# A decoder layer in one launch: down layer computed with tokens on the partitions, three decode buffers, a reordered first chunk

## The chip, the cores and the metric

One Trainium2 chip, all 8 cores. Cores 2b and 2b+1 hold batch element b: both compute attention and the small quantised block for all its 512 tokens, and in the feed-forward network each takes its own 256. The cores exchange nothing. The metric is the device time in microseconds of the slowest core. Engines by the profile's names: PE (TensorE; PEld is its weight load), DVE (VectorE), ACT (ScalarE), POOL (GpSimd), SP (the queue that issues the DMAs).

## The reference, cut to what matters

```python
# attention, 16 heads of 32, in chunks of 128 tokens, with a state kv carried on
q, k, v = x @ Wq, x @ Wk, x @ Wv;  q, k = rotary(q), rotary(k)
inter  = (q * q_decay) @ kv
intra  = ((q @ k.T) * dmask) @ v
kv     = r_C * kv + (k * k_decay).T @ v
x = layernorm(x + rms_norm(inter + intra, rms_w) @ Wo)
# quantised block: two int8-like linears, weights w = fside[512,512], v = ctx[512,256]
x = layernorm(x + expert(x, w, v))
# feed-forward, 4-bit weights with one fp16 scale per 128 inputs and output
gate, up = split(x @ dequant(gate_up_packed, gate_up_scales).T)   # 2 x 1408
h = silu(gate) * up
y = h @ dequant(down_packed, down_scales).T                       # 512 from 1408
x = layernorm(x + y / sqrt(mean(y * y) + 1e-6))
```

## The kernel before, in words

Every engine has one program, written out by hand; they meet at semaphores. PSUM is eight banks of 512 fp32 columns. `psum_order` lists all uses of banks in order and gives each use its turn; `start_use` on PE waits until the turn before on the same bank has been drained, so two uses of one bank are a dependence too. Scores of head group j=1 (`s1`) and the attention output (`attn`) share bank 1 in chunks 0 to 2: the attention product cannot start before the `s1` scores have been masked out of the bank.

**Attention.** There are NC = 4 chunks (n = 0 to 3). In `chunk(n)` PE computes, in this order: the q and k projections of chunk n+1 (`project`; 12 products of 128x512 each, in split precision hi/lo, line 1343), the scores of chunk n (L1412), the state sums (`kv`, L1424), half of the v projection of n+1, the inter part of attention (L1440, needs `s1` drained and the state), the intra part (L1447, needs all four masked score banks), the other half of v, the transposes of x of chunk n+2 (L1301), the output projection y (L1462 with `o_hi`, then L1468 with `o_lo`), between them one product that sums squares (L1398, needs POOL's `sq`), and the transposes of the rotated q and k of chunk n+1 (`turned`, L1390). POOL rotates q and k (L686 to L689) and scales k by its decay (L695). DVE, strictly in its program's order: residual and variance of chunk n-1, the masks (`masked`, L886, four of 128x512), the state, the normalisation of n-1 (L859), `attention_lo` (L891), `x_lo` (L798), `queries_decayed` (L878).

**Packed weights.** The 4-bit weights come as words `gu_words` and `dn_words`. DVE decodes them in three batches b (0 and 1 gate/up, 2 down) into fp8 patterns: `decode_values` (L812, L813), `decode_signs` (L817, L818), `join_signs` (L823). There are two `values` buffers; batch 2 reuses that of batch 0. PE turns the decoded values tile by tile (`weight_tile`, four matmuls of 128x128, L1356) into banks 6 and 7, and ACT copies them out (L463). 33 such tiles are strewn over the program by `BESIDE`, whose keys are places such as (1, 0): chunk 1, before the scores. `w` (1 MB, weights of the quantised block) lies over the packed words and is loaded in two halves after batches 1 and 2 are decoded; its column maxima (`w_max`) are transposed by PE (L1373) and reduced by DVE (L867). `column_ratios` (L831 to L837) prepares the scales of all 4-bit weights on DVE.

**Feed-forward.** Tiles `it` = 0 to 10 of 128 hidden features. For each, gate and up are sums over four k; PE adds a k (two products of 128x256 fp16, L1647), then ACT (L620) or DVE (L1192) multiplies the bank in place by the ratio of this scale to the next, and so on; after the last, ACT makes silu (L627) and DVE h (L1199). DVE splits h into `h_hi` (L1208), POOL into `h_lo` (L768). The down product holds a 128x128 tile of `dn` as the weights and streams h (256 tokens), so the output has its features on the partitions: per it and half of the features four products (L1631) in bank 4 or 5, then DVE (L1216) or ACT (L636) multiplies the half in place by ratio columns. After it = 9 the sums go to `yT`, it = 10 is summed apart, `join_down` adds both (L1226), PE transposes the result back (L1668) into `out0`, `out1`, and ACT squares it (L652). `ffn_order` interleaves: its come in groups (0,1,2), (3,4), ... (9,10); the downs of a group are done from the second round of the next group on, one after each round.

**The end.** From y_sq on: the root, z = y/rms + x2 (L1273), variance, root, scaling and two stores, for two token blocks c = 0, 1.

## Time and profile before

| | before |
|---|---|
| median of 3 runs | 174.15 us (173.87 to 174.77) |
| profiled execution, its own time | 173.02 us |
| its span, first to last instruction, slowest core (5) | 171.2 us |
| granted clock of the eight cores, mean | 0.979 to 0.986 |
| busy in the span: PE, DVE, ACT, POOL | 87%, 74%, 60%, 37% |

Points in time in the text are us from the span's start. The attention chunks run from 16 to about 86, the quantised block to 128, the feed-forward products to 161, the end to 171. A PE matmul row is longer than its pitch, because the ends of pipelined matmuls overlap; the merged rows of the chain of waits ("x8", "x24") give the pitch, and the text takes those.

### The profile page before, as it was taken

Reading aid. Unit: us, or ns where it says so; the run is one execution under the profiler, and the core shown is the slowest. Engines: PE = TensorE matmul, PEld = TensorE weight load, DVE = VectorE, ACT = ScalarE, POOL = GpSimd, SP = SyncE. Lnnn points to the kernel's source line nnn. Section 1 sums busy time; section 2 is a strip of 40 time slices with the busy share of each in tenths; the row PEclk is TensorE's granted clock in tenths of the full one; section 3 lists DMA queues with packets and bytes.
Section 4 is the critical chain, followed back from the end, with each engine's and each line's share of the span. In section 5 each row is a group of like instructions: output and inputs, shape, how many; then the busy total and the mean of one; then the engine's idle time right before and its main releaser. Section 6 shows DMA issues by size and latency. Waiting matters only on the chain.

```text
span 171.2 us, 3571 instructions; the slowest of 8 cores (170.0 to 171.2 us)
## 1 busy us (share of the span) xinstructions
PE 149.7 (87%) x1324; PEld 109.8 (64%) x1324; DVE 126.2 (74%) x264; ACT 103.1 (60%) x214; POOL 63.7 (37%) x97
## 2 busy tenths in 40 slices
PE   7999999689999999985896988988779999999800
PEld 2458788468878888865684555455347688888600
DVE  0074499518897709999998887797779899988663
ACT  3074676143426443420367897798789987887952
POOL 1000999931943074250465961620300431331000
PEclk9999999999999999999999999999999999999985
DMA  5999994000000301203000000000000000000003
GB/s 127 256 312 295 310 324 182 0 4 0 2 8 0 126 0 48 78 0 126 0 0 4 0 0 0 0 6 0 0 0 4 0 0 6 0 0 4 0 0 123
DMA packets 2608, 10.03 MB, mean 59 GB/s; under 512 B 672, under 2 KB 672, under 8 KB 1952
## 3 DMA queue, kind: packets, MB, share of 16 engines
q1 hardware_dynamic: 2592, 9.81, 18.0%
q8 instruction: 11, 0.18, 0.4%
q14 instruction: 5, 0.04, 0.1%
HBM read 9.29 MB, written 0.52 MB: 57 GB/s over the span
## 4 chain that ended last, share of the span: by engine, by line
PE 43%; DVE 27%; POOL 10%; ACT 8%; DMA 5%; issue 5%; SPq 0%; DVEq 0%; ACTq 0%; POOLq 0%
PE ps L1647 9%; PE ps L1343 8%; DMA raw<-in_wq 5%; PE ps L1631 5%; DVE masked L886 4%; POOL rot L686 3%; POOL w L740 2%; PE ps L1518 2%; PE ps L1560 2%; PE ps L1447 2%; PE ps L1468 2%; DVE values L823 2%; ACT q2T L549 1%; PE ps L1412 1%; PE ps L1356 1%
## 5 line engine op out<-in xcount | busy, mean ns | idle before, releaser
L686 POOL TENSOR_TENSOR rot<-qkv,tab 128x128 f32<-128x128 f32 x32 | 18.0, 593 | 28.4 <-ACT qkv L457 28.4
L620 ACT ACTIVATE ps<-ps,ratio_cols 128x256 f32<-128x256 f32 x49 | 19.2, 452 | 3.3 <-PE ps L1647 3.0
L1647 PE MATMUL ps<-x2T_hi,gu 128*128 128x256 f16 x88 | 20.4, 275 | 0.2 <-ACT x2T_hi L611 0.2
L1647 PE MATMUL ps<-x2T_lo,gu 128*128 128x256 f16 x88 | 20.2, 273 | 0.0
L768 POOL TENSOR_TENSOR h_lo<-h,h_hi 128x256 fp32r<-128x256 f32 x10 | 7.6, 775 | 27.1 <-DVE h_hi L1208 27.1
L1343 PE MATMUL ps<-wqkv_hi,xT_hi 128*128 128x512 f32 x40 | 16.5, 413 | 0.0
L1343 PE MATMUL ps<-wqkv_lo,xT_hi 128*128 128x512 f32 x40 | 15.9, 398 | 0.0
L1343 PE MATMUL ps<-wqkv_hi,xT_lo 128*128 128x512 f32 x40 | 14.7, 391 | 0.0
L1535 PE MATMUL ps<-ident 128*128 128x512 f16 x57 | 14.4, 379 | 0.0
L463 ACT ACTIVATE gu<-ps 128x512 f16<-128x512 f32 x22 | 12.2, 598 | 3.3 <-PE ps L1356 3.3
L886 DVE TENSOR_TENSOR masked<-ps,mask 128x512 f32<-128x512 f32 x16 | 9.9, 679 | 5.5 <-PE ps L1412 5.5
L457 ACT ACTIVATE qkv<-ps 128x512 f32<-128x512 f32 x12 | 7.2, 597 | 10.5 <-PE ps L1343 10.1
L1356 PE MATMUL ps<-ident,values 128*128 128x128 f16 x132 | 11.3, 220 | 2.1 <-ACT dn L463 1.3
L791 DVE TENSOR_TENSOR wqkv_lo<-raw,wqkv_hi 128x512 fp32r<-128x512 f32 x12 | 8.9, 793 | 5.4 <-ACT wqkv_hi L439 5.4
L485 ACT ACTIVATE o_hi<-ps 128x512 fp32r<-128x512 f32 x4 | 2.4, 599 | 16.9 <-PE ps L1447 16.9
L1356 PEld LDWEIGHTS ps<-ident,values 128*128 128x128 fp8e4 x132 | 8.1, 98 | 5.5 <-ACT dn L463 2.8
L1216 DVE TENSOR_TENSOR ps<-ps,ratio_cols 128x512 f32<-128x512 f32 x16 | 10.7, 691 | 0.6 <-PE ps L1631 0.4
L1647 PEld LDWEIGHTS ps<-x2T_hi,gu 128*128 128x128 f16 x88 | 8.5, 97 | 4.0 <-ACT ps L620 1.0
L1631 PE MATMUL ps<-h_hi,dn 128*128 128x256 f32 x44 | 10.3, 318 | 0.4
L798 DVE TENSOR_TENSOR xT_lo<-ps,xT_hi 128x512 fp32r<-128x512 f32 x4 | 2.7, 689 | 10.4 <-ACT xT_hi L450 10.4
L676 POOL TENSOR_TENSOR sq<-sq 128x256 f32<-128x256 f32 x4 | 3.0, 746 | 16.8 <-ACT sq L487 16.8
L1480 PE MATMUL ps<-zeros 128*128 128x512 f16 x27 | 8.3, 476 | 1.0 <-DVE zeros L934 1.0
(197 smaller groups left out, 383.9 us busy)
## 6 DMA issues: line engine op xcount, KB each, us to landing
xb<-in_x SPq DMA_DIRECT2D x2, 512.0 KB, 13.8
raw<-in_wq SPq DMA_DIRECT2D x1, 1024.0 KB, 9.1
raw<-in_wk SPq DMA_DIRECT2D x1, 1024.0 KB, 12.9
raw<-in_wv SPq DMA_DIRECT2D x1, 1024.0 KB, 15.3
wo_raw<-in_wo SPq DMA_DIRECT2D x1, 1024.0 KB, 18.5
mask<-in_masks SPq DMA_DIRECT2D x1, 1024.0 KB, 20.3
w<-in_w SPq DMA_DIRECT2D x2, 512.0 KB, 3.7
gu_words<-in_gu_words SPq DMA_DIRECT2D x1, 704.0 KB, 21.9
```

Of the source, the lines that this page charges most:

```text
L463: nc.scalar.activation(m[kind][:, at, :], bank(kind, at)[:, :], ACT.Copy, scale=FP8_TO_FP4)\
L620: nc.scalar.activation(part, part, ACT.Copy, scale=ratio(k * GU_TILES + it + (NI if kind == "up" else 0)))\
L686: nc.gpsimd.tensor_tensor(rot[:, i], x, f, ALU.mult).then_inc(s["rot_a"], 1)
L791: nc.vector.tensor_tensor(lo, raw, hi.bitcast(F32), ALU.subtract).then_inc(s["w_lo"], 1)
L886: nc.vector.tensor_tensor(m["masked"][:, j], in_groups(f"s{j}", n), m["mask"][:, j], ALU.mult)\
L1216: nc.vector.tensor_tensor(m["yT"][:, half * HALF_O:(half + 1) * HALF_O, :] if it == NI - 2 else sums, sums, m["ratio_cols"][:, col:col + H ...
L1343: last = nc.tensor.matmul(bank(u, n)[:, :], x[:, k, :], w[:, k, :], start=(ks[0] == 0 and at == 0), stop=(ks[-1] == NK - 1 and at == len(o ...
L1356: last = nc.tensor.matmul(bank(kind, at)[:, n * P:(n + 1) * P], values[:, g * P:(g + 1) * P], ident16[:, :], start=True, stop=True)
L1480: nc.tensor.matmul(core.ps[7][:, :].rearrange("p (n t) -> p n t", t=P), m["zeros16"][:, :], m["zeros16"][:, :].unsqueeze(1).broadcast_to([ ...
L1535: nc.tensor.matmul(bank(*after)[:, :].rearrange("p (n t) -> p n t", t=P), m["ident16"][:, :], m["ident16"][:, :].unsqueeze(1).broadcast_to ...
L1631: step = nc.tensor.matmul(bank("down", it, half)[:, o * OWN:(o + 1) * OWN], m["dn"][:, it, at:at + P], parts[i], start=it in (0, NI - 1) a ...
L1647: step = nc.tensor.matmul(bank(kind, it, k)[:, 0:OWN], m["gu"][:, it if kind == "gate" else NI + it, k * P:(k + 1) * P], part[:, k, :], st ...
```

## The change

- **Down layer.** Now a 128x128 piece of `h_hi` or `h_lo` (128 hidden features by 128 tokens) is held as the weights and `dn` streams with 512 columns: tokens come out on the partitions, four products per it (2 token blocks x hi, lo), and six for it = 10. The ratios then lie along the free axis: each of the two banks is multiplied in place by a row that is the same on all partitions (`ratio_rows`), all on DVE. The rows are made by one PE transpose of the ratio columns, an ACT copy, a store to DRAM and three loads that spread each row over 128 partitions (2.9 MB written to SBUF), issued from SP after y of the last chunk. For it = 10 POOL multiplies `dn` by its ratio beforehand and splits it in two, so that it accumulates on the others; `join_down`, the final transposes and `yT` go. `h_hi` moves from DVE to POOL, ahead of `h_lo`. The last rounds of `ffn_order` take one down more each.
- **Chunk 0.** The second half of `wo_lo` is computed after the masks; x of chunk 2 is transposed ahead of attention(0) (bank 7); q and k of chunk 1 are turned ahead of the sum of squares.
- **Decoding.** Three `values` buffers, and `signs` with room of its own. DVE: batch 0 at the end of chunk 0 as before; batch 1 whole, ahead of `masked(1)`; batch 2 whole, after `x_lo(3)` in chunk 1; in chunk 2 `w_max` 0 and then `column_ratios` stand ahead of `masked(2)`.
- **Tiles.** Gate/up tiles beside chunk 1: 2 instead of 7; chunk 2: 2 instead of 4; the last chunk: 10 instead of 3 (3 ahead of the inter part, 2 between inter and intra, 2 behind the hi products of y, 3 as before). `w_max` 0 is transposed in chunk 2 ahead of the scores instead of in chunk 3.
- **w** is one load of 1 MB after batch 2 is decoded.

```diff
 for _place, _count in (
-        [((1, 0), 1), ((1, 1), 2), ((1, 2), 2), ((1, 4), 2), ((2, 0), 2), ((2, 1), 2), ((NC - 1, 3), 3)]
+        [((1, 1), 2), ((2, 1), 2), ((NC - 1, 1), 3), ((NC - 1, "state"), 2), ((NC - 1, "y"), 2), ((NC - 1, 3), 3)]
         + [(("expert", 0), 2), (("expert", 1), 2), (("expert", 2), 1), (("expert", 3), 1), (("expert", 4), 2), (("expert", 5), 5),
            (("expert", 6), 5), (("expert", 7), 1)]):
     BESIDE[_place] = [_tiles.pop(0) for _ in range(_count)]
...
 BESIDE["expert", 0] += [("v_max", 0), ("v_max", 1)]
-BESIDE[NC - 1, 0] = [("w_max", 0)]
+BESIDE[NC - 2, 0] = [("w_max", 0)]
...
             rounds = [([(it, 0)], 1)] + [([(it, k), (late, k - 1)], 1 if k < NK - 2 else 2) for k in range(1, NK - 1)]
-            rounds += [([(late, NK - 2), (it, NK - 1)], 1), ([(late, NK - 1)], 0)]
+            rounds += [([(late, NK - 2), (it, NK - 1)], 2), ([(late, NK - 1)], 1)]
...
+        if n == 0:
+            yield turn(("xT", n + 2))
         yield turn(("attn", n))
-        if n + 2 < NC:
+        yield from at(n, "state")
+        if 0 < n < NC - 2:
             yield turn(("xT", n + 2))
         yield from at(n, 2)
         yield turn(("y", n))
-        if n == NC - 2:
+        yield from at(n, "y")
+        if n not in TURNED_EARLY:
+            yield turn(("ss", n))
+        if n in TURNED_EARLY:
             yield from map(turn, (("qT", n + 1), ("kT", n + 1)))
+            yield turn(("ss", n))
         yield from at(n, 3)
-        if n + 1 < NC and n != NC - 2:
+        if n + 1 < NC and n not in TURNED_EARLY:
             yield from map(turn, (("qT", n + 1), ("kT", n + 1)))
-        yield turn(("ss", n))
         yield from at(n, 4)
     yield from at("expert", 0)
     yield MAX_BANKS["x_max", NC - 1], ("x_max", NC - 1)
+    yield turn(("ratio_rows", 0))
 
     def expert(*names):
...
              ("scale_row", [P, E], F32), ("a_own", [P, NO, HALF], F32), ("w_scale_row", [P, E], F32)])
-    regions([("wo_hi", [P, NK, E], F32R)])
-    regions([("wo_raw", [P, NK, E], F32)], [("wo_lo", [P, NK, E], F32R)])
-    regions([("values", [P, 2, BATCH, 2, GROUP16], U16)])
...
 
-    sp.wait_ge(s["decoded"], 2)
-    sp.dma_start(m["w"][:, 0:NC // 2, :], a["w"][:, 0:NC // 2, :]).then_inc(s["w_in0"], 16)
+    sp.wait_ge(s["decoded"], 3)
+    sp.dma_start(m["w"][:, :, :], a["w"]).then_inc(s["w_in"], 16)
     sp.wait_ge(s["rot_done"], turns_done(NC - 1, 1))
     sp.dma_start(m["v"][:, :, :], a["v"]).then_inc(s["v_in"], 16)
-    sp.wait_ge(s["decoded"], 3)
-    sp.dma_start(m["w"][:, NC // 2:, :], a["w"][:, NC // 2:, :]).then_inc(s["w_in1"], 16)
+    core.wait_drained(sp, "ratio_rows", 0)
+    sp.dma_start(ratios, m["ratios_turned"][:, :]).then_inc(s["ratios_stored"], 16)
+    core.wait_full(sp, "y", NC - 1)
+    sp.wait_ge(s["ratios_stored"], 16)
+    for n in range(3):
+        its = slice(n * ROW_TILES, min((n + 1) * ROW_TILES, NI))
+        row = ratios.rearrange("(i k) p -> i (k p)", k=NK)[its, :].unsqueeze(0).broadcast_to([P, its.stop - its.start, E])
+        sp.dma_start(m[f"ratio_rows{n}"][:, :, :], row).then_inc(s["ratio_rows_in"], 16)
     for c in range(NO):
...
         beside(n, 1)
+        beside(n, "state")
         wait_full(act, "attn", n)
...
-        if n == NC - 2:
+        beside(n, "y")
+        if n in TURNED_EARLY:
             turned_out(n + 1)
         wait_full(act, "ss", n)
         nc.scalar.activation(m["rms"][:, 0, n:n + 1], bank("ss", n)[:, 0:1], ACT.Sqrt, bias=eps, scale=1.0 / E)\
             .then_inc(drain("ss", n), 1)
-        if n + 1 < NC and n != NC - 2:
+        if n + 1 < NC and n not in TURNED_EARLY:
             turned_out(n + 1)
         beside(n, 3)
...
     act_s = m["act_s"]
+    wait_full(act, "ratio_rows", 0)
+    nc.scalar.activation(m["ratios_turned"][:, :], bank("ratio_rows", 0)[0:DN_COLS, 0:P], ACT.Copy)\
+        .then_inc(drain("ratio_rows", 0), 1)
     beside("expert", 1)
     smooth_root(0)
...
 
-    for it in range(NI - 1):
+    wait_drained(pool, "dn", NI - 1)
+    wait_drained(pool, "v_row", 0)
+    pool.wait_ge(s["v_scaled"], 1)
+    pool.wait_ge(s["ratio_rows_in"], 3 * 16)
+    nc.gpsimd.tensor_tensor(m["last_dn"][:, :], m["dn"][:, NI - 1, :].bitcast(F32), m["ratio_rows2"][:, (NI - 1) % ROW_TILES, :],
+                            ALU.mult).then_inc(s["last_dn_scaled"], 1)
+    pool.wait_ge(s["last_dn_scaled"], 1)
+    nc.gpsimd.tensor_scalar(m["last_dn_hi"][:, :], m["last_dn"][:, :], 1.0, None, ALU.mult).then_inc(s["last_dn_parts"], 1)
+    pool.wait_ge(s["last_dn_parts"], 1)
+    nc.gpsimd.tensor_tensor(m["last_dn_lo"][:, :], m["last_dn"][:, :], m["last_dn_hi"][:, :].bitcast(F32), ALU.subtract)\
+        .then_inc(s["last_dn_parts"], 1)
+
+    for it in range(NI):
+        wait_drained(pool, "up", it, NK - 1)
+        if it >= 4:
+            wait_full(pool, "down", it - 4, 1)
+        nc.gpsimd.tensor_scalar(m["h_hi"][:, it % 4, :], m["h"][:, it % 3, :], 1.0, None, ALU.mult).then_inc(s["h_hi_done"], 1)
         pool.wait_ge(s["h_hi_done"], it + 1)
         nc.gpsimd.tensor_tensor(m["h_lo"][:, it % 4, :], m["h"][:, it % 3, :], m["h_hi"][:, it % 4, :].bitcast(F32),
...
     def masked(n):
-        if n == NC - 1:
-            dve.wait_ge(s["decoded"], NC - 1)
         for j in range(HG):
...
             residual_of(n - 1)
+        if n == 1:
+            decode(1)
+        if n == 2:
+            beside(n, 0)
+            column_ratios()
         masked(n)
         wait_full(dve, "kv", n)
         kv, sums = m["kv"][:, n % 2], bank("kv", n)[:, 0:NG * D].rearrange("p (g d) -> p g d", g=NG)
@@ -906,26 +929,16 @@
             normalise_of(n - 1)
 
         if n == 0:
+            weight_lo(3, range(NK // 2, NK))
             attention_lo(n)
             x_lo(n + 2)
             queries_decayed(n + 1)
-            decode_values(n)
-            decode_signs(n)
-            join_signs(n)
+            decode(0)
             return
-        if n < 2:
-            decode_values(n)
-        if n == 2:
...
-            decode_signs(n)
+        if n == 1:
             x_lo(n + 2)
-            join_signs(n)
-        if n == 2:
-            decode_values(n)
-            decode_signs(n)
-            join_signs(n)
+            decode(2)
         if n != NC - 2:
             beside(n, 3)
         queries_decayed(n + 1)
...
     attention_lo(NC - 1)
-    feature_max("w_max", 0)
     residual_variance(NC - 2)
...
-    def join_down(half):
-
-        wait_full(dve, "down", NI - 1, half)
-        wait_drained(dve, "down", NI - 2, half)
-        for o in range(half * HALF_O, (half + 1) * HALF_O):
-            yT = m["yT"][:, o, :]
-            step = nc.vector.scalar_tensor_tensor(yT, bank("down", NI - 1, half)[:, o % HALF_O * OWN:(o % HALF_O + 1) * OWN],
-                                                  ratio(GU_COLS + (NI - 1) * NK + o), yT, ALU.mult, ALU.add)
-            step.then_inc(s["joined"], 1)
+    def scale_down(it, c):
+
+        wait_full(dve, "down", it, c)
+        if (it, c) == (0, 0):
+            dve.wait_ge(s["ratio_rows_in"], 3 * 16)
+        sums, row = bank("down", it, c)[:, :], m[f"ratio_rows{it // ROW_TILES}"][:, it % ROW_TILES, :]
+        nc.vector.tensor_tensor(sums, sums, row, ALU.mult).then_inc(drain("down", it, c), 1)
 
     def own_x2(c):
...
@@ -1233,29 +1226,16 @@
                                 ALU.subtract, ALU.mult).then_inc(s["x2_done"], 1)
 
     for kind, it, k in ffn_order():
-        if kind == "down" and it == NI - 1:
-            join_down(k)
-        elif kind == "down" and down_on_vector(it, k):
+        if kind == "down" and it < NI - 1:
             scale_down(it, k)
-            if (it, k) == (NI - 3, 0):
-                product(NI - 1)
-                hidden_hi(NI - 1)
-                dve.wait_ge(s["h_hi_done"], NI)
-                nc.vector.tensor_tensor(m["h_lo"][:, (NI - 1) % 4, :], m["h"][:, (NI - 1) % 3, :],
-                                        m["h_hi"][:, (NI - 1) % 4, :].bitcast(F32), ALU.subtract).then_inc(s["last_lo_done"], 1)
         elif kind == "up" and k < NK - 1 and up_on_vector(it, k):
             scale_up(it, k)
-        elif kind == "up" and k == NK - 1 and it < NI - 1:
...
-                if it == NI - 2 == group[0]:
-                    hidden_hi(it)
-                elif it == group[-1]:
-                    for each in group:
-                        hidden_hi(each)
-                    if 1 <= n < 1 + NO:
...
     for c in range(NO):
-        nc.vector.scalar_tensor_tensor(z[:, c, :], bank(f"out{c}", 0)[:, :], m["f_small"][:, 0, c:c + 1], m["x2"][:, c, :],
-                                       ALU.mult, ALU.add).then_inc(drain(f"out{c}", 0), 1)
+        wait_full(dve, "down", NI - 1, c)
+        then_wait(nc.vector.scalar_tensor_tensor(z[:, c, :], bank("down", NI - 1, c)[:, :], m["f_small"][:, 0, c:c + 1], m["x2"][:, c, :],
+                                                 ALU.mult, ALU.add))
...
             project(n + 1, 2, range(NK // 2, NK) if n == 0 else range(0, NK // 2))
+        if n == 0:
+            transpose_x(n + 2)
 
...
+        beside(n, "state")
         for j in range(HG):
             wait_drained(pe, f"s{j}", n)
         for g in range(NG):
@@ -1449,7 +1432,7 @@
         step.then_inc(filled, 1)
         if 0 < n < NC - 1:
             project(n + 1, 2, range(NK // 2, NK))
-        if n + 2 < NC:
+        if 0 < n < NC - 2:
...
                 nc.tensor.matmul(bank("y", n)[:, :], m["o_hi"][:, k, :], weights[:, k, :], start=(k == 0 and i == 0), stop=False)
-        if n == NC - 2:
+        beside(n, "y")
+        if n in TURNED_EARLY:
             turned(n + 1)
         sum_of_squares(n)
...
     features_of("x_max", NC - 1)
+    pe.wait_ge(s["ratios_set"], 1)
+    filled = start_use(pe, "ratio_rows", 0)
+    nc.tensor.transpose(bank("ratio_rows", 0)[0:DN_COLS, 0:P], m["ratio_cols"][:, GU_COLS:GU_COLS + DN_COLS], ident[:, :])\
+        .then_inc(filled, 1)
     beside("expert", 1)
     beside("expert", 2)
...
+        filled = start_use(pe, "down", it, c)
+        tokens = slice(c * P, (c + 1) * P)
+        hi, lo, weights = m["h_hi"][:, it % 4, tokens], m["h_lo"][:, it % 4, tokens], m["dn"][:, it, :]
+        order = ((hi, weights), (lo, weights))
+        if it == NI - 1:
+            pe.wait_ge(s["last_dn_parts"], 2)
+            order = ((hi, m["last_dn_hi"][:, :]), (hi, m["last_dn_lo"][:, :]), (lo, m["last_dn_hi"][:, :]))
         pe.wait_ge(s["h_hi_done"], it + 1)
-        for i in range(2):
-            for half in halves:
-                for o in range(HALF_O):
-                    at = (half * HALF_O + o) * P
-                    step = nc.tensor.matmul(bank("down", it, half)[:, o * OWN:(o + 1) * OWN], m["dn"][:, it, at:at + P], parts[i],
-                                            start=it in (0, NI - 1) and i == 0 and o == 0, stop=i == 1, skip_group_check=True)
-                if i == 1:
-                    step.then_inc(filled[halves.index(half)], 1)
-            if i == 0:
-                pe.wait_ge(*((s["h_lo_done"], it + 1) if it < NI - 1 else (s["last_lo_done"], 1)))
+        for i, (part, moving) in enumerate(order):
+            if part is lo:
+                pe.wait_ge(s["h_lo_done"], it + 1)
+            step = nc.tensor.matmul(bank("down", it, c)[:, :], part, moving, start=(it == 0 and i == 0),
+                                    stop=(i == len(order) - 1), skip_group_check=True)
+        step.then_inc(filled, 1)
...
-            down(it, (n,))
-        elif kind != "down" and (kind, it, n) not in first_uses:
+        if kind == "down":
+            down(it, n)
+        elif (kind, it, n) not in first_uses:
             gate_up((kind, it, n))
-    down(NI - 1, (0, 1))
-
-    filled = [start_use(pe, f"out{c}", 0) for c in range(NO)]
-    for o in range(NK):
```

## Rows read from the trace of the kernel before

**Rows 1.** Chain of waits (start us, us, what, in order of time), chunks.
```profile
27.56 1.23 DVE wo_lo L793 x2
38.73 5.47 PE ps L1343 x24
52.00 0.45 PE ps L1356 x8
73.53 3.08 DVE values L823
77.25 2.48 DVE masked L886 x4
```

**Rows 2.** Timeline of PE, chunks 0 to 3: start, us, instruction [idle before <-releaser].
```profile
31.95 1.08 PE L1447 MATMUL ps<-masked,qkv 128*32 128x128 f32 x32 [1.26 <-DVE masked L886]
...
37.69 1.03 PE L1390 MATMUL ps<-ident,qkv 128*128 128x128 f32 x8
...
48.90 1.08 PE L1447 MATMUL ps<-masked,qkv 128*32 128x128 f32 x32
...
63.19 1.17 PE L1412 MATMUL ps<-qT,kT 32*128 32x128 f32 x32
...
67.72 1.08 PE L1447 MATMUL ps<-masked,qkv 128*32 128x128 f32 x32
...
75.39 1.17 PE L1412 MATMUL ps<-qT,kT 32*128 32x128 f32 x32
```

**Rows 3.** Timeline of DVE, chunks 0 to 2, same columns.
```profile
41.43 1.63 DVE L823 TENSOR_TENSOR values<-values,signs 128x2816 uint16<-128x2816 uint16 x1
...
45.55 2.48 DVE L886 TENSOR_TENSOR masked<-ps,mask 128x512 f32<-128x512 f32 x4 [0.69 <-PE ps L1412]
...
64.38 2.48 DVE L886 TENSOR_TENSOR masked<-ps,mask 128x512 f32<-128x512 f32 x4 [4.84 <-PE ps L1412]
...
67.63 0.22 DVE L831 TENSOR_SCALAR ratio_cols<-scale 128x132 f32<-128x132 f16 x1
...
69.94 0.17 DVE L837 TENSOR_SCALAR ratio_cols<-scale_cols 128x8 f32<-128x8 f32 x1
```

**Rows 4.** POOL: instructions of L686 (duration ns min/median/max), then timeline at 73.
```profile
L686 POOL TENSOR_TENSOR rot<-qkv,tab x32: 449/458/1187, 17.3 to 64.7; 128x128 f32<-128x128 f32 x32
...
73.07 2.17 POOL L711 TENSOR_TENSOR x_parts<-xb,own 128x1024 f32<-128x1024 f32 x1
```

**Rows 5.** DMA issues: tile, queue, count, KB each, median us to landing.
```profile
raw<-in_wq SPq DMA_DIRECT2D x1, 1024.0 KB, 9.1
...
w<-in_w SPq DMA_DIRECT2D x2, 512.0 KB, 3.7
```

**Rows 6.** Engines' busy time (count) in a stretch, PEclk, DMA share, GB/s: feed-forward.
```profile
128.20:160.80 32.60, 32.08 (x264) 26.52 (x264) 29.10 (x63) 28.04 (x71) 7.56 (x10) 1.00 0.01 2
```

**Rows 7.** Chain of waits, feed-forward and the way to the end.
```profile
138.91 0.39 DVE h L1199
...
144.75 0.39 DVE h L1199
...
149.28 0.47 PE ps L1631 x4
...
159.29 1.46 PE ps L1631 x10
...
161.41 1.43 PE ps L1668 x7
162.86 0.70 ACT y_sq L652 x2
```

**Rows 8.** Groups by line and form, from 108 on: count | busy us, mean ns | idle before.
```profile
L1216 DVE TENSOR_TENSOR ps<-ps,ratio_cols 128x512 f32<-128x512 f32 x16 | 10.7, 691 | 0.6 <-PE ps L1631 0.4
...
L768 POOL TENSOR_TENSOR h_lo<-h,h_hi 128x256 fp32r<-128x256 f32 x10 | 7.6, 775 | 27.1 <-DVE h_hi L1208 27.1
...
L1208 DVE TENSOR_SCALAR h_hi<-h 128x256 fp32r<-128x256 f32 x11 | 3.4, 338 | 0.3
```

114 lines of the change are left out of this document (42 added, 72 removed), and 4 rows, old and new, of the table BANK_OF.

## The prediction

> **What bounds the kernel now.** I read the chain of waits first, then the timelines of PE and DVE between its pieces. The chain lies on PE through chunks 1 and 2: the projections alone are 24 products in 5.47 us, 0.228 each [rows 1]. DVE is idle 4.84 us before its masks of chunk 2 and 0.69 before those of chunk 1: there PE sets the pace [rows 3]. Then it turns: after attention(2) DVE decodes batch 2, and the masks of chunk 3 start at 77.25 although their scores started at 75.39 [rows 1, 2]. In the feed-forward stretch PE is busy 32.08 of 32.60 us, but DVE 29.10 and ACT 28.04 [rows 6], so a little work on any of them moves the round; the last 10 us are one chain over PE, DVE, PE, ACT, DVE [rows 7].
>
> **Feed-forward, rounds.** The turned product is no cheaper on PE: four of 256 columns take 0.47 per half and it [rows 7], two of 512 columns in the same split precision 2 x 0.228 = 0.46 [rows 1]. PE gains 0.2 over 20 downs. What changes is DVE. A group of two its takes 144.75 - 138.91 = 5.84 us [rows 7]. PE has in it 32 gate/up products and four downs, about 3.6 + 1.9 = 5.4; DVE has h twice, h_hi twice (0.29 of pitch, at a mean of 0.338 [rows 8]), x2, three gate or up scalings and four down scalings of 0.6 to 0.7 [rows 8], which fills the 5.84. Without h_hi, and with the wait for it, DVE needs 5.84 - 0.6 = 5.2 to 5.4 and PE sets the pace. The two groups that also carry x2 give 0.4 each. Together 0.8; if POOL's additional work holds up x2, nothing: 0 to 1.0. The operand change of the scaling (a row in place of a broadcast column) is the form of the masks, 4 in 2.48, 0.62 each [rows 1], no dearer than 0.69 [rows 8].
>
> POOL's h_hi is not in the trace in this form. Bounds: 0.449, its 128x128 products [rows 4], and 0.775, its 128x256 two-input form [rows 8]. I take 0.55, since one input is read less. Two pairs of 0.55 + 0.75 are 2.6 per group of 5.4, and a down comes at least a round after its h: hidden. In front of it POOL prepares the last dn (three instructions, some 3 us from 126 on); the first h is wanted at 134. Its cover is 5 us.
>
> **Feed-forward, the tail.** Before: last downs from 159.29 for 1.46, join, seven transposes at 161.41 for 1.43, y_sq at 162.86 [rows 7]. After, worked forward with everything 0.8 earlier and two downs taken into the last rounds: the last gate/up products end at 156.6, and from there DVE is the chain: scaling (7,1) until 156.8, (8,0) 157.4, h(10) 157.9, then (8,1), (9,0), (9,1) at 0.6 each, until 158.5, 159.1, 159.7. h(10) goes through POOL in 0.55 + 0.75 and its hops, ready at 159.3. Down (10,0) starts at 159.2 behind scaling (9,0), three products of 0.228, full at 160.0 with its latency; (10,1) starts at 159.8, full at 160.7. y_sq(0) starts at 160.0 instead of 162.86; y_sq(1) followed 0.92 behind the first before and still can. From there nothing changes. So this part is -2.9 (0.8 of it from the rounds), with bounds -2.0 (no gain in the rounds) and -3.2.
>
> **Ratio rows.** One transpose and a small ACT copy ahead of the quantised block's roots; ACT had 0.4 us of idle there, so 0 (0.2 if not). The store and 2.9 MB of loads start at about 90. At the speed of the first loads, 1 MB in 9.1 with 0.5 MB ahead of it [rows 5], they take under 25 us; the cover is until 126. Cost 0.
>
> **Chunk 0.** Of the wo_lo work two instructions, 1.23 us from 27.56 [rows 1], leave the way to the masks; the scores end at 28.7, so the masks start 0.6 earlier, and the attention that waited 1.26 for them [rows 2] too. The transposes of x (0.44) fall into that wait. Turning q and k (1.03 as a row, 0.87 of pitch [rows 2]) now lies in PE's wait for the squares, 1.1 long as worked forward (y's hi products end at 35.0, POOL has folded at 36.0). Projection of chunk 2 starts 1.3 earlier, at 37.2. wo_lo's second half ends before its products: covered by attention itself.
>
> **Chunk 1.** Seven tiles leave chunks 1 and 2 (0.225 each, eight matmuls in 0.45 [rows 1]): 1.6 us of PE where PE sets the pace, and w_max 0 adds 0.44. But DVE: batch 0 ends at 40.4, the residual at 42.3, and then batch 1 stands ahead of the masks of chunk 1. Alone a batch is four instructions at a pitch of 0.43 and a join of 1.63 [rows 3], 3.4 us. It now falls on POOL's rotation of chunk 2. There the two block each other: a rotation instruction has a median of 458 ns and a maximum of 1187 (at 42.19, beside the join) [rows 4], and the join of batch 2, begun at 73.53 beside the 2.17 us of x_parts from 73.07 [rows 4], took 3.08 [rows 1]. So each of the five decode instructions can wait for one POOL instruction: 0 to 5 x 0.45. I take 1.3 (three of them). The batch ends at 47.0 (45.7 to 48.0). The masks of chunk 1 start at 47.1 instead of 45.55. PE has other work until 46.3 and then waits, since the inter part needs s1 out of bank 1; the intra part starts 2.6 behind the masks, at 49.7 instead of 48.90 [rows 2]. The 1.3 of chunk 0 are spent: +0.8. Bounds -0.5 (no wait at all) and +1.8 (all five wait).
>
> The Trainium skill ("SBUF — State Buffer", section "SBUF: two separate sides") calls the port pair of DVE and POOL an exclusive lock, held for a full instruction by whichever starts first. The maximum of 1187 agrees. By that rule alone, with POOL never idle, the batch takes 3.4 + 5 x 0.45 = 5.6 and the kernel would be 0.9 us slower than I forecast.
>
> **Chunk 2.** From attention(1) to the scores of chunk 2 PE had 13.3 us (49.9 to 63.19 [rows 2]); four tiles behind it and two before the scores go (1.35), w_max 0 comes (0.44). PE would transpose w at 62.6. Batch 2 ends at 57.8 (no POOL beside it), and only then can w be fetched: 512 KB took 3.7 [rows 5], and a second 512 KB at about 300 GB/s adds 1.7, so it lands 5.5 after its issue, at 63.35; bounds 4.5 and 9.1 [rows 5], nearest to the w row. PE waits 0.75 and the scores start at 63.85. On DVE w_max 0 (0.6) and column_ratios (67.63 to 70.1, 2.5 us [rows 3]) now stand ahead of the masks; they can't use DVE's old idle 4.84, because w_max waits for PE's transposes. Masks at 67.05 instead of 64.4, intra part at 69.65 instead of 67.72 [rows 2]: +1.9. Then batch 2 no longer lies behind it. The scores of chunk 3 follow 6.2 after the end of attention(2) (6.67 less w_max 0), at 76.9, masks at 78.1 instead of 77.25: the removed stall of DVE gives back 1.1. **+0.9** for the chunks. The ten tiles of the last chunk lie in PE's waits for masks, o_hi and the squares; two banks and 0.6 of ACT each hold three tiles to 1.2 us, done before the masks are. From 86 to 128 all moves along.
>
> The sum: +0.9 - 2.9 = -2.0. The profiled execution took 173.02 (span 171.2 and 1.8 around it), so 171.0 for it; the median is 1.13 above it, 174.15, so 172.15.
>
> The Trainium skill ("TensorE: Matmul & The Clock Gate", "Back-to-back issue gap") gives about 131 ns per product of 512 columns in a sustained stream. The rows have 228. By the page 46 turned products would save 4.5 us of PE; the DVE chain of the tail would keep most of it from the end, so I give it no chance of its own.
>
> **Rivals.**
> 1. *The decoding is hidden.* Batch 1 slips between POOL's instructions; DVE's idle in chunks 1 and 2 and PE's lead speak for it, the two blocked instructions of rows 4 against. Attention(1) then starts 0.5 earlier, all the later waits stay as counted, and the masks of chunk 3 come at 76.8, with a quicker w at 76.1: -0.5 to -1.2, with -2.9: 170.8 to 170.0.
> 2. *The w load decides* (slower). w can't start before batch 2 is decoded, and PE, then DVE's w_max, then the masks queue behind its landing. Each us beyond 5.5 costs one. For: the only 1 MB load with a time took 9.1 [rows 5]. Against: that one had 0.5 MB ahead of it and others behind. At 9.1: 172.15 + 3.6 = 175.7. It decides from 7.5 on, where the kernel is even.
> 3. *The tail gives less.* The rounds don't shorten, as ACT (28.04 of 32.60 [rows 6]) or POOL's h takes DVE's place, and h(10)'s two POOL steps at 0.78 come last: -1.9. With the chunks at +1.0 to +1.7: 173.2 to 173.9.
>
> **How the numbers follow.** Forecast 0.48, its own range 171.1 to 173.2; rival 1 0.22, rival 2 0.12, rival 3 0.18. The range 170.0 to 174.1 leaves out most of rival 2 and the edges. A measurement of this kernel tells about 0.5% (0.9 us) from no change. Faster (under 173.3): 0.46 + 0.22 + 0.03 = 0.71; same 0.17; slower (over 175.0) 0.12.
>
> **What would show it.** On DVE the decode of batch 1 between residual and masks of chunk 1, 4.7 us long; PE idle about 2 us before the inter part of chunk 1; a short wait of PE for w; DVE idle, then column_ratios, before the masks of chunk 2, and about 1.3 idle on PE; masks of chunk 3 near 78; group period 5.4; from the last down to y_sq no gap; the stretch from x2T's end to y_sq(0) 2.9 shorter. Wrong if the masks of chunk 3 come before 77 (the chunks gain) or after 80 (w), or if PE's granted clock falls below full in the new waits.

## The result, and the profile after the change

The changed kernel takes 183.88 us (median of 5 runs, 183.25 to 187.1) where the kernel before took 174.15: the ratio is 1.0545, 95% interval 1.0497 to 1.0594. The forecast was 172.1 us, a gain. The profiled execution took 183.56 us, its slowest core a span of 181.8 (before 171.2), and the mean granted clocks of the cores fell from 0.979 to 0.986 to 0.949 to 0.969.

To see where it went, I cut the span at five events that every core has, and took the median over the eight cores of each piece (in brackets lowest and highest). "Masks n" is the start of DVE's masks of chunk n, "o_hi" ACT's o_hi of the last chunk, "gate" the first gate product, "y_sq" the first y_sq.

| piece, us | before | changed | forecast of the change |
|---|---|---|---|
| masks 0 to masks 1 | 16.2 | 17.9 | +2.1 |
| masks 1 to masks 2 | 18.8 | 23.1 (20.9 to 24.5) | +1.1 |
| masks 2 to masks 3 | 12.9 | 12.2 (11.4 to 13.0) | -1.8 |
| masks 3 to o_hi | 3.75 | 8.8 (8.8 to 9.8) | 0 |
| o_hi to gate | 47.3 | 48.4 | 0 |
| gate to y_sq | 34.6 | 32.1 (32.0 to 33.1) | -2.9 |
| y_sq to the end | 5.9 | 6.2 | 0 |

So the loss lies in three places: between the masks of chunks 1 and 2, behind those of chunk 3, and 1.0 us just ahead of the feed-forward part. Most of the feed-forward gain came. Against the forecast the pieces are off by -0.4, +3.2, +1.1, +5.1, +1.1, +0.4 and +0.3 us, together 10.8 of the 11.7 us between 172.15 and 183.88; the rest lies ahead of masks 0 or in the spread of the cores and was not followed.

The first fence is PE's timeline of core 7, the slowest (start us, us, instruction, idle before and its releaser); before the change PE waited for masks in chunk 0 but in chunks 1 and 2 not at all [rows 2].

```profile
43.19 1.17 PE L1392 MATMUL ps<-qT,kT 32*128 32x128 f32 x32
...
47.87 0.67 PE L1323 MATMUL ps<-wqkv_hi,xT_hi 128*128 128x512 f32 x1 [2.56 <-DVE masked L904]
...
51.99 1.08 PE L1430 MATMUL ps<-masked,qkv 128*32 128x128 f32 x32
...
65.73 0.63 PE L1353 MATMUL ps<-ident,w 128*128 128x128 f32 x4 [0.83 <-DMA w<-in_w]
...
70.80 0.50 PE L1323 MATMUL ps<-wqkv_hi,xT_hi 128*128 128x512 f32 x1 [2.40 <-DVE masked L904]
72.75 1.93 PE L1422 MATMUL ps<-qdT,kv 32*32 32x128 f32 x32
...
81.81 1.17 PE L1392 MATMUL ps<-qT,kT 32*128 32x128 f32 x32
87.00 1.03 PE L1336 MATMUL ps<-ident,values 128*128 128x128 f16 x8 [3.68 <-DVE x_colmax L887]
87.96 1.93 PE L1422 MATMUL ps<-qdT,kv 32*32 32x128 f32 x32
90.78 1.84 PE L1430 MATMUL ps<-masked,qkv 128*32 128x128 f32 x32
```

Three things are to be seen. Twice a *projection* (L1323, the v half of chunk n+1) waits for masked: its bank is 0 (`"s0": 0, "v": 0`), and s0 is in it until the masks read it. In chunk 3 a *tile* waits 3.68 us for x_colmax. And 32 small products that take 1.08 when all is well take 1.93 behind the waits. The next fence is DVE of the same core.

```profile
42.69 0.65 DVE L827 TENSOR_SCALAR values<-gu_words 128x1408 uint16<-128x1408 uint16 x1
43.26 0.78 DVE L828 TENSOR_SCALAR values<-gu_words 128x1408 uint16<-128x1408 uint16 x1
...
45.46 1.76 DVE L838 TENSOR_TENSOR values<-values,signs 128x2816 uint16<-128x2816 uint16 x1
47.13 2.47 DVE L904 TENSOR_TENSOR masked<-ps,mask 128x512 f32<-128x512 f32 x4
...
66.39 0.69 DVE L887 TENSOR_REDUCE w_colmax<-ps 128x4 f32<-128x512 f32 x1 [3.19 <-PE ps L1353]
67.00 0.38 DVE L851 TENSOR_SCALAR ratio_cols<-scale 128x132 f32<-128x132 f16 x1
...
70.05 2.48 DVE L904 TENSOR_TENSOR masked<-ps,mask 128x512 f32<-128x512 f32 x4
...
83.00 2.48 DVE L904 TENSOR_TENSOR masked<-ps,mask 128x512 f32<-128x512 f32 x4 [1.20 <-PE ps L1392]
85.41 0.15 DVE L866 RECIPROCAL rms<-rms 128x1 f32<-128x1 f32 x1
85.59 0.75 DVE L868 SCALAR_TENSOR_TENSOR xb<-ps,rms,xb 128x512 f32<-128x512 f32 x1
86.26 0.68 DVE L887 TENSOR_REDUCE x_colmax<-ps 128x4 f32<-128x512 f32 x1
```

The masks of chunk 1 start at 47.13 (forecast 47.1; 45.55 in [rows 3]). The last line is the cause of the 3.68: x_max 1 takes its turn in the two banks of the tiles, and DVE reduces it only after masks and residual. The last fence of the chunks is the view of windows (core 7: stretch, length, busy of PE, PEld, DVE, ACT, POOL, granted clock, DMA share, GB/s), of the stretches behind the three waits.

```profile
47.80:53.00 5.20, 5.13 (x70) 3.62 (x70) 2.62 (x7) 0.00 (x0) 2.05 (x4) 0.67 0.01 2
71.00:76.00 5.00, 5.00 (x71) 3.40 (x70) 2.34 (x6) 0.00 (x0) 0.00 (x0) 0.66 0.05 17
...
87.00:92.60 5.60, 5.60 (x81) 4.32 (x81) 0.00 (x0) 2.17 (x4) 0.00 (x0) 0.52 0.01 3
```

PE is busy for the whole of them, at a granted clock of 0.52 to 0.67: a good part at 1.2 GHz instead of 2.4. Last the feed-forward part, the timelines of DVE and then of POOL, core 7.

```profile
137.52 1.76 DVE L1187 TENSOR_SCALAR x2p<-x_parts,mv,ln 128x512 f32<-128x512 f32 x1
139.34 0.77 DVE L1187 TENSOR_SCALAR x2p<-x_parts,mv,ln 128x512 f32<-128x512 f32 x1
...
151.65 0.92 DVE L1211 SCALAR_TENSOR_TENSOR h<-ps,ratio_cols,silu 128x256 f32<-128x256 f32 x2
...
157.09 0.92 DVE L1211 SCALAR_TENSOR_TENSOR h<-ps,ratio_cols,silu 128x256 f32<-128x256 f32 x2
...
171.39 1.36 DVE L1221 TENSOR_TENSOR ps<-ps,ratio_rows 128x512 f32<-128x512 f32 x2 [0.16 <-PE ps L1623]
```

```profile
137.52 1.26 POOL L771 TENSOR_TENSOR last_dn<-dn,ratio_rows 128x512 f32<-128x512 f32 x1 [1.99 <-ACT dn L471]
138.87 1.70 POOL L774 TENSOR_SCALAR last_dn_hi<-last_dn 128x512 fp32r<-128x512 f32 x1
...
169.13 0.85 POOL L783 TENSOR_SCALAR h_hi<-h 128x256 fp32r<-128x256 f32 x1 [2.75 <-DVE h L1211]
```

The groups of POOL's two operations, of the stretch from 118 us on (count, busy us, mean ns, idle before):

```profile
L783 POOL TENSOR_SCALAR h_hi<-h 128x256 fp32r<-128x256 f32 x11 | 9.7, 885 | 12.0 <-DVE h L1211 12.0
L785 POOL TENSOR_TENSOR h_lo<-h,h_hi 128x256 fp32r<-128x256 f32 x11 | 8.0, 729 | 0.9
```

A group of two its takes 157.09 - 151.65 = 5.44 us, forecast 5.4, before 5.84 [rows 7]. But POOL's last_dn starts in the same moment as the first x2p, and that takes 1.76 instead of 0.77.

### The profile page after: what moved, and what is told of

Read it like the earlier page. It is cut to its first block, busy times and chain, and to the rows that moved or that the text cites. A ratio compares the mean times of both kernels' runs of the same rounds, so it can differ in the third digit from the quotient of the medians.

```text
span 181.8 us, 3470 instructions; the slowest of 8 cores (178.0 to 181.8 us)
## 1 busy us (share of the span) xinstructions
PE 153.1 (84%) x1275; PEld 108.1 (59%) x1275; DVE 123.5 (68%) x252; ACT 100.3 (55%) x207; POOL 79.2 (44%) x112
## 3 DMA queue, kind: packets, MB, share of 16 engines
q1 hardware_dynamic: 2935, 12.72, 20.9%
## 4 chain that ended last, share of the span: by engine, by line
PE 47%; DVE 26%; DMA 8%; ACT 7%; issue 5%; POOL 5%; SPq 0%; DVEq 0%; POOLq 0%
PE ps L1636 11%; PE ps L1323 9%; DMA raw<-in_wq 5%; PE ps L1623 5%; DVE masked L904 3%; DMA w<-in_w 3%; PE ps L1430 3%; PE ps L1422 3%; POOL w L741 2%; PE ps L1506 2%; PE ps L1445 2%; PE ps L1548 2%; DVE x2p L1187 1%; ACT q2T L559 1%; DVE xb L868 1%
## 5 line engine op out<-in xcount | busy, mean ns | idle before, releaser
L1323 PE MATMUL ps<-wqkv_hi,xT_hi 128*128 128x512 f32 x40 | 16.9, 422 | 5.0 <-DVE masked L904 5.0
L1336 PE MATMUL ps<-ident,values 128*128 128x128 f16 x132 | 12.1, 231 | 5.8 <-DVE x_colmax L887 3.7
L1323 PE MATMUL ps<-wqkv_lo,xT_hi 128*128 128x512 f32 x40 | 16.6, 415 | 0.0
L1323 PE MATMUL ps<-wqkv_hi,xT_lo 128*128 128x512 f32 x40 | 15.3, 407 | 0.0
L783 POOL TENSOR_SCALAR h_hi<-h 128x256 fp32r<-128x256 f32 x11 | 9.7, 885 | 12.0 <-DVE h L1211 12.0
L1336 PEld LDWEIGHTS ps<-ident,values 128*128 128x128 fp8e4 x132 | 8.6, 103 | 9.6 <-DVE x_colmax L887 3.9
L1221 DVE TENSOR_TENSOR ps<-ps,ratio_rows 128x512 f32<-128x512 f32 x20 | 13.5, 696 | 1.0 <-PE ps L1623 1.0
L1323 PEld LDWEIGHTS ps<-wqkv_hi,xT_hi 128*128 128x128 f32 x40 | 7.7, 191 | 7.1 <-DVE masked L904 5.3
L909 DVE TENSOR_TENSOR o_lo<-ps,o_hi 128x512 fp32r<-128x512 f32 x4 | 2.8, 691 | 13.2 <-ACT o_hi L494 13.2
## 6 DMA issues: line engine op xcount, KB each, us to landing
wo_raw<-in_wo SPq DMA_DIRECT2D x1, 1024.0 KB, 15.3
```

The lines of the kernel that those rows point to most:

```text
L783: nc.gpsimd.tensor_scalar(m["h_hi"][:, it % 4, :], m["h"][:, it % 3, :], 1.0, None, ALU.mult).then_inc(s["h_hi_done"], 1)
L1221: nc.vector.tensor_tensor(sums, sums, row, ALU.mult).then_inc(drain("down", it, c), 1)
L1323: last = nc.tensor.matmul(bank(u, n)[:, :], x[:, k, :], w[:, k, :], start=(ks[0] == 0 and at == 0), stop=(ks[-1] == NK - 1 and at == len(o ...
L1336: last = nc.tensor.matmul(bank(kind, at)[:, n * P:(n + 1) * P], values[:, g * P:(g + 1) * P], ident16[:, :], start=True, stop=True)
```

## The experiments

Every variant of the changed kernel has one wait more, at the head of the sign decoding of batches 1 and 2 (for the join of the batch before). The theory after the comparison: each new wait of PE has a place of its own (bank 0, the tiles' bank, x2p beside POOL), and behind each the clock falls. The rivals: DVE's late masks alone cost this whatever the banks are; or the clock is all of it.

**xmax_first.** x_max 1 is reduced ahead of the last chunk's masks.

```diff
         if n != NC - 2:
             beside(n, 3)
         queries_decayed(n + 1)
...
+        if n == NC - 2:
+            beside(n, 3)
...
     residual_sum(NC - 2)
-    beside(NC - 2, 3)
```

> The changed kernel, with one reduction moved on VectorE: x_max of chunk 1 is reduced behind queries_decayed(3), ahead of the masks of the last chunk, instead of behind them. Theory A (the bank): x_max 1 lies in the pair of banks 6 and 7 that the tiles use; PE's second tile of the last chunk waits 3.68 us for it and all of inter and intra part queue behind, the last of them at half clock. Then the attention of the last chunk ends about 1.1 us after its masks instead of 7.1, the wait is gone, and the time falls by 5 to 6.5 us, to about 178. Theory B (ScalarE's copies of the five tiles, 0.6 us each, hold the banks): only about 1 us is gained and the wait ends on ACT instead.

Measured: 179.50 us, ratio 1.0281 (1.0206 to 1.0355), 4.4 less than the changed kernel: far more than theory B, but short of theory A's 5 to 6.5. PE of its slowest core, 3:

```profile
84.71 0.40 PE L1339 MATMUL ps<-ident,values 128*128 128x128 f16 x4 [0.47 <-ACT gu L471]
85.04 1.07 PE L1425 MATMUL ps<-qdT,kv 32*32 32x128 f32 x32
...
86.60 1.08 PE L1433 MATMUL ps<-masked,qkv 128*32 128x128 f32 x32
```

The wait of 3.68 is gone, and with it the half clock. Masks 3 to o_hi takes 4.03 us in every core, not 8.8 to 9.8, so this piece alone gives 4.8 in the median.

**clock_held.** PE runs products that nobody reads (8, 7 and 13 of them) in the three waits; all waits stay.

```diff
+        for _ in range(count):
+            nc.tensor.matmul(bank(kind, at)[:, :]..., m["ident16"][:, :], ..., start=True, stop=True)
```

> The changed kernel, with filler products of 512 columns on PE (8, 7 and 13) in the three long waits of chunks 1, 2 and 3, each in a bank whose tile has been copied out; every real wait stays. Theory A (half the loss is the clock): PE runs at 1.2 GHz behind each wait (v half 2.73 us instead of 1.39, inter 1.39 or 1.86 instead of 1.0, the stretch 87.0 to 92.6 of 5.6 instead of about 2.9); held at 2.4 GHz the time falls by 5 us or more (1.7 + 1.2 + 2.7). Theory B (the waits are the loss, and the slow stretches are hidden behind VectorE): under 1.5 us.

Measured: 179.44 us, ratio 1.0283 (1.0224 to 1.0341), 4.4 less as well: short of the 5, far over the 1.5. Core 2, its slowest:

```profile
80.84 2.98 PE L1362 MATMUL ps<-ident 128*128 128x512 f16 x13 [0.69 <-ACT gu L471]
84.39 1.07 PE L1437 MATMUL ps<-qdT,kv 32*32 32x128 f32 x32
85.95 1.08 PE L1445 MATMUL ps<-masked,qkv 128*32 128x128 f32 x32
```

Its window behind the first wait, where core 7 of the changed kernel had 0.67:

```profile
47.80:53.00 5.20, 5.20 (x80) 4.00 (x79) 2.68 (x6) 1.25 (x3) 1.52 (x3) 1.00 0.00 2
```

DVE's order and the banks are as changed, so this much of the loss is clock. In medians masks 1 to 2 falls from 23.1 to 21.4, masks 2 to 3 from 12.2 to 11.5, masks 3 to o_hi from 8.8 to 7.25.

**v_own_bank.** The v half of chunks 2 and 3 gets banks 6 and 7.

```diff
-("xT", 2): 7, ("q", 1): 6, ("k", 1): 7, ("v", 1): 6, ("s3", NC - 1): 3,
+("xT", 2): 7, ("q", 1): 6, ("k", 1): 7, ("v", 1): 6, ("v", 2): 6, ("v", 3): 7, ("s3", NC - 1): 3,
```

> The changed kernel, with the v projections of chunks 2 and 3 in banks 6 and 7 instead of bank 0, which they share with the s0 scores. Theory A: the half projection (1.4 us) no longer waits for the first mask and fills most of PE's 2.56 and 2.40 us; attention(1) and (2) each come about 2 us earlier, partly since the clock stays up; 3 to 4.5 us in all. Theory B: the masks set the time of the attention anyway (they end at 49.6 and 72.5), so it gives the 2.3 and 2.0 us between their end and the intra part at most, and the wait of the last chunk is as before; below 1.5 us would say that the clock still falls.

Measured: 179.82 us, ratio 1.0319 (1.0264 to 1.0375), 4.1 less, within theory A. Core 0:

```profile
45.65 0.50 PE L1325 MATMUL ps<-wqkv_hi,xT_hi 128*128 128x512 f32 x1 [0.46 <-ACT gu L471]
48.36 1.08 PE L1424 MATMUL ps<-qdT,kv 32*32 32x128 f32 x32 [1.06 <-DVE masked L906]
49.65 1.08 PE L1432 MATMUL ps<-masked,qkv 128*32 128x128 f32 x32 [0.21 <-DVE masked L906]
...
82.84 1.03 PE L1338 MATMUL ps<-ident,values 128*128 128x128 f16 x8 [3.68 <-DVE x_colmax L889]
```

The v half runs in the wait, and the intra part of chunk 1 starts at 49.65, where the forecast had 49.7. The tile's wait stays.

**xmax_vown.** Both edits together.

> The changed kernel with both: x_max 1 reduced ahead of the last chunk's masks, and the v half of chunks 2 and 3 in banks of its own. Theory A (the three causes are separate places on one chain; each alone gave 4.1 to 4.4 us, and they add, except where both take away the same stretch of half clock): 7.5 to 8.5 us less than the changed kernel, 175.4 to 176.4 us, 1.007 to 1.013 of the kernel before; the rest over it is decoding ahead of the masks and the wait for w. Theory B (both gain only by keeping the clock up, so the second adds little): 178.5 to 179.5 us.

Measured: 174.75 us, ratio 1.0026 (1.0002 to 1.0049), 9.1 less than the changed kernel. The two add up fully (4.4 + 4.1 = 8.5), so they are separate places on one chain; the rival that both only hold the clock has fallen. The 9.1 is even a little over theory A's 7.5 to 8.5, and I have no cause for the rest; xmax_vown ran on another chip than the two. Masks 0 to masks 3 takes 49.4 us, 1.45 more than before. The forecast had +2.1 + 1.1 - 1.8 = +1.4, but the pieces are +1.7, +1.9 and -2.1, so the sum agrees partly by luck.

**order, order_x2p.** On top of xmax_first DVE's order is turned back in chunks 1 and 2. w_max 0 also goes back to the last chunk, in PE's program too (bank 2), so PE no longer waits for w in chunk 2. order_x2p also has the last line below, in POOL's program ahead of last_dn.

```diff
-        if n == 1:
-            decode(1)
-        if n == 2:
-            beside(n, 0)
-            column_ratios()
         masked(n)
...
+        if n == 1:
+            decode_values(1)
         attention_lo(n)
         if n == 1:
+            decode_signs(1)
             x_lo(n + 2)
+            join_signs(1)
             decode(2)
+        if n == 2:
+            column_ratios()
...
+    pool.wait_ge(s["x2p_done"], NO)
```

> The changed kernel with x_max 1 reduced ahead of the last chunk's masks, and VectorE's order turned back in chunks 1 and 2: masks(1) ahead of decoding, batch 1 of gate and up weights decoded around attention_lo(1) and x_lo(3), batch 2 behind them, the ratios of the features behind attention_lo(2), w_max 0 reduced in the last chunk. Chunk 0's new order, the tiles beside the last chunk, w in one load and the turned down layer stay. Theory A (VectorE's place in front of the masks is what made every wait of chunks 1 to 3, and the load and the tiles cost nothing by themselves): masks(3) 2 to 3.5 us earlier than the 77.25 of before, 169.5 to 171.5 us, 0.973 to 0.985 of the kernel before. Theory B (the last chunk cannot hold the tiles in its waits, or w in one load comes late by itself): masks(3) at 75 or earlier but o_hi no earlier than before, 173.5 us or more.

> The kernel order, and GpSimd waits for the four x2p operations before it scales the last tile of down weights. Theory A: 1.0 us less than order, 168.5 to 170.5 us. Theory B: within 0.3 us of order.

Measured: order 169.62 us, ratio 0.9712 (0.9654 to 0.9770); order_x2p 167.37 us, ratio 0.9589 (0.9551 to 0.9627), which beats both kernels. The timeline of order_x2p's DVE, core 0:

```profile
44.37 2.48 DVE L906 TENSOR_TENSOR masked<-ps,mask 128x512 f32<-128x512 f32 x4 [1.60 <-PE ps L1397]
...
61.73 2.48 DVE L906 TENSOR_TENSOR masked<-ps,mask 128x512 f32<-128x512 f32 x4 [1.28 <-PE ps L1397]
...
73.18 2.48 DVE L906 TENSOR_TENSOR masked<-ps,mask 128x512 f32<-128x512 f32 x4
```

Masks 0 to 3 takes 43.9 us, 4.0 less than before (47.9), with all the seven tiles beside the last chunk and w in one load. With DVE at the masks in time no PE wait is left at bank 0 or at w. Masks 3 to o_hi is 4.03 against 3.75, so the tiles cost 0.3.

**chunk1_back, chunk2_back.** Each turns only one chunk of xmax_vown back, with the edits above. So chunk2_back takes away both DVE's order in chunk 2 and PE's wait for w there.

> The kernel xmax_vown, with chunk 1 alone turned back on VectorE: masks(1) first, batch 1 decoded around attention_lo(1) and x_lo(3). Chunk 2 stays as changed: w_max 0 and the ratios of the features ahead of masks(2). The kernel order has both turned back and takes 5.1 us less than xmax_vown. Theory A (the delays follow the late masks: masks(1) came about 3.1 us late in xmax_vown, and in chunk 2 the wait for w, 1.4 us, and the ratios, 3 us, hold masks(2) again): batch 2 is decoded 2 to 3 us earlier, w starts and lands as much earlier, and this gives 2 to 3 us less than xmax_vown, 171.8 to 172.8 us. Theory B (chunk 2's order alone makes the delay, since masks(2) waits for w and the ratios however early chunk 1 ends): less than 1 us less, 173.8 to 174.7 us. Theory C (chunk 1 alone makes it): 4.5 us or more less, 170.2 us or less.

> The kernel xmax_vown, with chunk 2 alone turned back on VectorE: masks(2) first, the ratios of the features behind attention_lo(2), w_max 0 reduced in the last chunk. Chunk 1 stays as changed: batch 1 decoded ahead of masks(1). With chunk 1 alone turned back the stretch from masks(0) to masks(3) of core 0 took 48.9 us, with both 43.95, with neither 49.7. Theory A (in chunk 1 the order costs 2.5 us by itself, and a late masks(2) hid that in chunk1_back; the rest of the 5.8 is chunk 2's): masks(0) to masks(3) 46 to 47 us, 2 to 3.5 us less than xmax_vown, 0.983 to 0.991 of the kernel before. Theory B (chunk 2's wait for w is the only thing that makes chunk 1's order cost anything): 44 to 45 us from masks(0) to masks(3), 4.5 us or more less than xmax_vown, 0.977 or less. Theory C (chunk 1's order is what costs, and chunk 2's delay is only its echo): 49 us or more, no less than xmax_vown.

Measured: chunk1_back 176.44 us, ratio 1.0081 (1.0050 to 1.0111), no gain on xmax_vown; chunk2_back 172.29 us, ratio 0.9868 (0.9805 to 0.9930), masks 0 to 3 in 46.6 us: theory A of it. In chunk1_back masks 1 comes 2.7 us earlier, and masks 1 to 2 takes 2.1 longer in the median, up to 3.7. Counted from masks 0, batch 2 is decoded no sooner (29.1 us behind it against 28.7, core 0): x_lo(3) comes 1.1 earlier, but the join of batch 1, 1.6, now stands between it and batch 2. So w is fetched no sooner, and PE, there earlier, waits for it: 1.69 to 3.26 us in the eight cores, in xmax_vown 0.39 to 1.41. xmax_vown's core 0, then chunk1_back's core 2, each the longest wait of its kernel (the load of core 2 took 6.2 us, those of the others 4.7 to 5.2):

```profile
64.35 0.63 PE L1356 MATMUL ps<-ident,w 128*128 128x128 f32 x4 [1.41 <-DMA w<-in_w]
```

```profile
64.96 1.09 PE L1358 MATMUL ps<-ident,w 128*128 128x128 f32 x4 [3.26 <-DMA w<-in_w]
```

My theory A of chunk1_back, 2 to 3 us, was wrong: the load of w decides chunk 2 once PE is early. It is the mechanism of rival 2 of the prediction, in a kernel without the bank waits. That is also why chunk 1's order costs 2.7 (46.6 - 43.9) with chunk 2 turned back, and 0.4 without (49.4 - 49.0).

**down_only, down_only_x2p.** The turned down layer on the chunks of before; the second has POOL wait for x2p.

> Only the turned down layer (with its ratio rows, h_hi on GpSimd and the prepared last tile) on the chunks as they were before: batches, tiles, w in two loads, chunk 0 and the order of VectorE as in the kernel before; three values buffers are kept. Theory A: from the first gate product to y_sq 32.1 us instead of 34.55 (-2.5), +1.0 because x2p waits for GpSimd's last_dn, +0.2 in the tail: 1.2 to 1.5 us faster than before, about 172.8. Theory B (ratio rows or their DMA cost something in the quantised block): no faster than before.

> The turned down layer on the attention of before, as in down_only, and GpSimd waits for the four x2p operations before it scales the last tile of down weights. Theory A (in down_only the first x2p took 1.75 us instead of 0.75 because GpSimd's scaling ran beside it, and GpSimd's three operations have 5 us of cover afterwards): x2p 0.75 again, first gate product 1.0 us earlier, about 1.0 us less than down_only, 172.6 us, 0.991 of the kernel before. Theory B (the scaling's cost comes back later, at the first h_hi or at the last products, or x2p is slow for another cause): no more than 0.3 us less than down_only, 173.3 to 173.6 us.

Measured: down_only 173.54 us, ratio 0.9965 (0.9927 to 1.0002); down_only_x2p 171.92 us, ratio 0.9850 (0.9803 to 0.9897). down_only misses its theory A (1.2 to 1.5 us gained, 0.8 measured). The wait gives 2.0 us by the ratios (1.15% of 174.4), and order_x2p against order 2.2; theory A had 1.0. With these intervals each of the two differences is uncertain by about 1 us, so I go by the pieces. Windows of core 3 of down_only, of the stretches from the second half of x2's transposes on, then of down_only_x2p:

```profile
127.40:130.00 2.60, 2.35 (x13) 1.61 (x14) 1.56 (x5) 1.64 (x6) 1.69 (x2) 0.67 0.00 0
130.00:135.00 5.00, 5.00 (x40) 4.13 (x39) 4.03 (x10) 4.22 (x11) 0.00 (x0) 0.83 0.01 3
```

```profile
126.50:129.00 2.50, 2.26 (x17) 1.44 (x18) 1.73 (x6) 2.15 (x8) 2.31 (x2) 1.00 0.00 0
129.00:134.00 5.00, 5.00 (x48) 4.08 (x45) 4.64 (x12) 4.91 (x12) 2.55 (x3) 1.00 0.01 3
```

O_hi to gate is 1.0 shorter in all cores, and PE's wait for x2p falls from 1.54 to 0.54. In down_only gate to y_sq took 33.1 to 33.5 in four of the eight cores and 32.1 in the others; with the wait it is 32.0 to 32.1 in all. So 1.0 of the gain is in every core, and the rest, 1.0 to 1.4 in the cores that had it, comes with the granted clock. No filler was tried in this wait; that the fall follows from it is read from these windows.

**last_h_vector.** order_x2p with h_hi of the last two inner tiles back on DVE.

> The kernel order_x2p, but VectorE rounds h to h_hi for the last two of the eleven inner tiles, as before the change, instead of GpSimd. Theory A (in the tail GpSimd's h_hi of 0.85 us is on the chain from the last h to the last products, where VectorE's took 0.34): the last h_hi 0.5 us earlier after its h and the second scaling of the last sums earlier with it, 0.3 to 0.6 us less than order_x2p, 166.8 to 167.1 us. Theory B (in these tiles VectorE is the bound: the 0.34 us that it takes twice delays its scaling of the sums, which the last products wait for): no change or up to 0.4 us more.

Measured: 169.45 us, ratio 0.9689 (0.9655 to 0.9724). On the chip that ran this one, chunk0_back and chunk1_back the start was slower: the granted clock was 0.81 to 0.86 from 20 to 32 us in the two variants of order_x2p, and the kernel before took 175.42. So I read the pieces: gate to y_sq is 32.48 us in the median of the cores, 32.07 in order_x2p, and the others are equal from masks 0 on but for 0.15. Theory B: DVE is what the last products wait for, and 0.3 us twice delays its scaling. In the rows:

```profile
152.87 0.29 DVE L1223 TENSOR_SCALAR h_hi<-h 128x256 fp32r<-128x256 f32 x1
```

```profile
155.74 0.50 PE L1634 MATMUL ps<-dn,h_hi 128*128 128x512 f32 x1 [0.59 <-DVE ps L1232]
```

**chunk0_back.** order_x2p with the transposes of chunk 2's x and the turned q and k of chunk 1 back behind the intra part of chunk 0 (the half of wo_lo stays moved).

> The kernel order_x2p with chunk 0 as before the change: the transposes of chunk 2's x and the turned q and k of chunk 1 stand behind chunk 0's intra part again. Theory A (the new order of chunk 0 gives the 1.3 us that the forecast has for it, and it is not made up later): 1.0 to 1.5 us more than order_x2p, 168.4 to 168.9 us. Theory B (its gain falls into waits of chunks 1 to 3): within 0.4 us of order_x2p.

Measured: 169.59 us, ratio 0.9695 (0.9645 to 0.9745), on the same chip as last_h_vector; against order_x2p's ratio it is 1.8 us more, over both theories, against last_h_vector's nothing, so the times don't settle it. The pieces do: masks 0 to masks 1 takes 16.1 us, 15.3 in last_h_vector, and everything behind it is alike. Against order_x2p, on the other chip, it is 1.0 (15.15). So the new order of chunk 0 gives 0.8 to 1.0, between the two theories, and none of it is made up later.

## Why the prediction was wrong, step by step

**Chunk 0, right.** Forecast -1.3: 0.6 ahead of the masks, 0.7 behind. From the last split of wqkv to masks 0 it is 8.48 us instead of 8.99 in the median of the cores, -0.5; behind it -0.8 to -1.0 (chunk0_back).

**Chunk 1, the step that failed: "PE has other work until 46.3 and then waits, since the inter part needs s1 out of bank 1".** That other work was the v half, which needs s0 out of bank 0, and so stands behind the same masks. The decoding itself was sized well: 42.69 to 47.13, 4.4 us against 4.7. That masks 1 came only 0.03 off is luck: counted from masks 0 they came 0.5 earlier than forecast, and this core's masks 0 about as much later. The sum lacked 1.4 us of PE's work behind the wait, here and in chunk 2. Masks 1 to 2 grew by 4.3 instead of 1.1; the 3.2 are about this 1.4 and the 1.7 of the lower clock below. With v in banks of its own the intra part starts where the forecast had it (49.65).

**The lock.** Alone a decoding instruction takes 0.52 and the join 1.63 (the same lines at 56.7 in the changed kernel); beside POOL's rotations they took 0.65 to 0.78 and 1.76, so 1.0 in all, where I had 1.3. POOL paid more: four of its rotation instructions, begun at 44.31, took 3.62 us instead of 4 x 0.45, and the one beside the join, begun at 45.70, took 1.83.

```profile
44.31 3.62 POOL L687 TENSOR_TENSOR rot<-qkv,tab 128x128 f32<-128x128 f32 x4
```

The Trainium skill ("SBUF — State Buffer", section "SBUF: two separate sides") lets whichever starts first hold the shared ports for its whole instruction, where the VectorE instruction is in a two-port mode or has two SBUF inputs. Of this, POOL's 1.83 beside the join of 1.76 agrees. VectorE's side does not: by the rule I had 5.6 us for the batch, and the rows show 4.4. Beside last_dn VectorE comes nearer to it: 1.76 for x2p is its 0.77 and most of POOL's 1.26.

**The clock, not in the sum.** The prediction named it under what would prove it wrong and gave it no price, so it stood at nothing in the sum without a reason. In medians it was 1.7, 0.7 and 1.6 us for the three places (clock_held), and since it hits the cores unequally the slowest pays more.

**Chunk 2, right but for that.** The wait for w was 0.83 in core 7 (forecast 0.75), the landing 5.37 after its issue (5.5); over the eight cores the load took 4.7 to 6.0 and the wait 0.17 to 1.44; the ratios took 2.9 us rather than 2.5.

**Chunk 3, a term missed: "the ten tiles of the last chunk lie in PE's waits".** The tiles' products do; their bank does not come free. x_max 1 uses it between two tiles, and its reader stood behind masks and residual on DVE. Cost 4.4 us (xmax_first). By hand: the second tile waits for 86.26 + 0.68 and starts at 87.00, where PE was free from 83.32 (87.00 - 3.68).

**Before the feed-forward part: "Its cover is 5 us" for last_dn.** The three POOL instructions were indeed done long before the first h (141.9 against 146.8). The cover counted only who waits for POOL, not who runs beside it: 1.0 us of DVE on the path, and in some cores about 1 more at the lower clock (down_only_x2p).

**Feed-forward, right in kind, 0.4 too large.** -2.48 in the rows, -2.9 forecast. The groups gave what was said (5.44), and the turned products go at 0.23 us each, as the rows had it. In the tail two terms were 0.2 too small. The first product of it = 10 starts 31.1 after the first gate product instead of 30.9, behind the scaling of (9,0); that scaling waited 0.16 for a product whose h_lo POOL had only just finished, since h_hi takes 0.885 there (forecast 0.55, upper bound 0.775, both too low). And the last three products and their latency took 1.0 instead of 0.8. The h_lo of it = 10 came later too, 31.4 instead of 31.0, but its product started at 31.7 and did not wait for it. From y_sq to the start of the last z it is 5.62 instead of 5.36.

**Ratio rows, right.** The loads landed 6.5 us after their issue, the last and smaller one 8.9, and no wait names them.

**The rivals.** Rival 1 ("decoding hidden") fell with the decode of 4.4 us; that order lands near its 170.0 to 170.8 says nothing for it, since there DVE's order is another. Rival 2 had the right side and the wrong place. What it takes to see the real one is to go through the banks of every instruction queued behind a late reader, and that the sum did for one instruction only.

**What stays open.** Whether the granted clock can be told ahead: after the same wait of 2.56 us it fell in some cores and not in others (core 7 here 0.67, core 2 1.00). Why masks 0 come up to 5 us apart in the cores of one execution (27.0 to 32.0 in xmax_first) was not looked into. A shorter h_hi on POOL was not tried.

## What to carry to other kernels

Before work is put ahead of a reader of a PSUM bank, list every instruction queued on TensorE behind that bank, also those that reuse it for something else, and give each filler a bank that no late reader owns. When an operation moves to GpSimd, ask not only who waits for it but which VectorE instruction on the path it runs beside; one wait there gave about 2 us of the slowest core, 1.0 of it in every core. A new TensorE wait has a second price, the stretch behind it at the lower clock, and the slowest core sets the time.

## What the runs showed of the hardware

- Behind waits of 1.54, 2.56 and 3.68 us the granted clock of the next 2.6 to 5.6 us was 0.67, 0.67 and 0.52, PE being busy nearly all through: a part of it at 1.2 GHz. The same 2.56 left core 2 of the changed kernel at 1.00, and the 1.54 left four cores of eight at 1.00 in down_only.
- Beside VectorE's decoding, four GpSimd products of 128x128 took 3.62 us, twice their 0.45 each, the one beside the join 1.83; the VectorE instructions took 0.65 to 0.78 instead of 0.52.
- GpSimd writes h_hi (128x256, f32 to fp32r, one input) in 0.885 us, more than h_lo with two inputs, 0.729. VectorE does the same in 0.29.
- A VectorE tensor_scalar of 128x512 took 1.76 us beside a GpSimd product that started with it, 0.77 beside the next GpSimd instruction.
- 32 products of 32x128 take 1.07 us at full clock and 1.93 in a stretch granted 0.52.
- On the chip of last_h_vector and chunk0_back the granted clock from 20 to 32 us was 0.81 in cores 0 to 3 of both kernels and 0.85 to 0.86 in cores 4 to 7, with PE busy; masks 0 came 9.82 us behind the last split of wqkv instead of 8.48.
